# A graph network layer on one core: the norm's square root, reciprocal and shift taken once per step of two groups, and the normalising moved two groups later

## The chip, the core and the metric

The kernel runs on one core of a Trainium2 chip. Its time is the device time of one execution in microseconds (us). It is compared with the kernel before on the same chip; of several runs the median counts.

## The reference

50,000 nodes with 128 features, 25,000 edges sorted by destination. Three graph convolutions, a residual and a layer norm; then one typed convolution (three weight matrices, chosen by edge type, mean over incoming edges), a residual and a second layer norm.

```python
def conv(h, i):
    msg = h[src] * edge_weight[:, None]
    agg = segment_sum(msg, dst, num_segments=N)
    return agg @ W_rel[i] + b_rel[i] + h @ W_root[i]
h = relu(conv(x, 0)); h = relu(conv(h, 1)); h = conv(h, 2)
x = layernorm(x + h)                      # (v - mean) / sqrt(var + eps) over 128 features
msg = sum over g of mask_g * (x[src] @ W[g] + b[g])
x = layernorm(x + relu(segment_sum(msg, dst) / max(deg, 1)))
```

## The kernel before

**Tiling.** Nodes are worked on in groups of 512 (`NG = 4` tiles of 128), two groups to a step: 98 groups, 49 steps (`STEPS`). There are four layers, `l` = 0 to 3. Layers 0 and 1 have no norm. Layer 2 (`l == LAYERS - 1`) ends in the first layer norm, layer 3 (`l == LAYERS`) is the typed convolution and ends in the second. The rows of the first 26 steps (`RES_STEPS`) stay on the chip between layers in `kept`; those of the other 23 go through memory, so in layer 3 their residual is loaded again (`load_residual`, a transfer of 512 KB into the ring `resid`, four steps deep, whose view by tiles is `pre`), and in layer 2 their transposed features come back from `spill` (`load_features`, 512 KB).

**Order.** Nothing is scheduled by a planner. Each engine has its own instruction stream, written as a function `step(m)` that `walk` calls for every step, the middle ones in hardware loops of four steps. Inside a step stands a loop `for b` over the two groups; I call one turn of it a half step, with `g` = 2m + b. An offset says how far behind a piece of work runs: `statistics(l, g.plus(-2))` in half step g works on group g - 2. Engines meet at semaphores only. `DRAIN` extra steps at the end let what runs behind finish.

**The layer norm of a group** passes between two engines:
- VectorE adds the residual (L968 in layer 2; L1027 `residual` in layer 3, for group g - 1), takes four `bn_stats` (L981, group g - 2) and four `bn_aggr` (L992, mean and variance, same group);
- ScalarE takes the square root (L1436, `deviation`, group g - 3);
- VectorE takes the reciprocal (L1000) and -mean times it (L1009, `shift`), both for group g - 3;
- ScalarE normalises four tiles with scale and shift (L1453, `normalise`, group g - 4), and after b = 1 stores the step m - 2 (L1466, 512 KB; in layer 2 to `h`, in layer 3 to the output).

**Layer 3 on VectorE** in one half step: `residual`, then `take_grade` 1 and 2 (L949, masked copies in PSUM that choose the message by type; the second waits for the first's own semaphore), with the reciprocal between them; `placement` (L914, the one-hot matrix that TensorE multiplies by), four `bn_stats`, the shift, four `bn_aggr`. The `bn_aggr` wait for the semaphore of the `bn_stats` ahead of them.

**ScalarE's queue for transfers.** All of ScalarE's transfers go to one queue in program order: the store, the residual's load, in layer 2 the features' load and `plain_rows` (256 KB, L1378), in layer 3 `edge_rows` (264 KB, L1382). In step m the residual of step m + 1 is loaded at the start of b = 0. VectorE uses it in layer 2 at b = 0 of step m + 2, in layer 3 at b = 1 of step m + 1. In layer 3 ScalarE also scales the messages (`scale_rows`, L1363, waits for the second masked copy) and copies the transposed edges (L1351).

## Time and profile before

| | us |
|---|---|
| median of 3 runs | 1457.86 |
| the runs | 1457.24 to 1475.45 |
| profiled execution | 1456.28 |
| its span | 1454.4 |
| busy: PE / VectorE / ScalarE / GpSimd | 1195.4 / 996.4 / 726.3 / 836.5 |

The span is what the profiler recorded from the first to the last instruction; the execution's own time is 1.9 us longer. The busy times are sums over the whole program, whose stages have different limits, so they don't say what bounds any of them. Layer 2's stage runs to about 1051 us, layer 3's steps begin at about 1097 us; between them the first edges of layer 3 are gathered and multiplied.

### The profile page before, as it was taken

Reading aid. Unit: us, or ns where it says so; the run is one execution under the profiler, and the core shown is the slowest. Engines: PE = TensorE matmul, PEld = TensorE weight load, DVE = VectorE, ACT = ScalarE, POOL = GpSimd, SP = SyncE. Lnnn points to the kernel's source line nnn. Section 1 sums busy time; section 2 is a strip of 40 time slices with the busy share of each in tenths; the row PEclk is TensorE's granted clock in tenths of the full one; section 3 lists DMA queues with packets and bytes.
Section 4 is the critical chain, followed back from the end, with each engine's and each line's share of the span. In section 5 each row is a group of like instructions: output and inputs, shape, how many; then the busy total and the mean of one; then the engine's idle time right before and its main releaser. Section 6 shows DMA issues by size and latency. Waiting matters only on the chain.

```text
span 1454.4 us, 34083 instructions
## 1 busy us (share of the span) xinstructions
PE 1195.4 (82%) x6476; PEld 863.5 (59%) x6476; DVE 996.4 (69%) x3893; ACT 726.3 (50%) x1674; POOL 836.5 (58%) x1153
## 2 busy tenths in 40 slices
PE   0699999999669998888478886777569999989994
PEld 0588888788448886666355554555425555545554
DVE  2466665565646564454369997888617999999997
ACT  0244443222124442222148886777724777777776
POOL 5776665661177776661377765563076666665620
PEclk9999999999879999999789998999869999999995
DMA  2699999999668888999689999999625777789996
GB/s 70 175 299 302 302 305 311 359 378 355 232 184 280 279 277 295 375 393 363 227 244 338 343 340 311 363 374 385 222 80 160 211 210 210 210 260 283 288 283 204
DMA packets 293053, 402.99 MB, mean 277 GB/s; under 512 B 43478, under 2 KB 202838, under 8 KB 292970
## 3 DMA queue, kind: packets, MB, share of 16 engines
q10 hardware_dynamic: 87120, 266.66, 49.5%
q1 hardware_dynamic: 180538, 83.68, 21.5%
q0 software_dynamic: 25312, 51.78, 13.1%
q8 instruction: 24, 0.39, 0.1%
q14 instruction: 59, 0.48, 0.1%
HBM read 222.78 MB, written 179.16 MB: 276 GB/s over the span
## 4 chain that ended last, share of the span: by engine, by line
PE 30%; DMA 17%; DVE 15%; issue 14%; ACT 7%; ACTq 4%; POOL 4%; SPq 3%; DVEq 1%; POOLq 0%
PE ps_node L1243 8%; PE ps_node L1234 8%; PE ps_pair L1266 7%; DVE ln_stats L981 6%; DMA feat_t<-spill 5%; ACT kept L1453 4%; POOL gather_ring L639 4%; DMA win<-edge_rows 3%; ACT rows L1453 3%; DVE ps_pair L949 3%; DMA win<-plain_rows 2%; DMA edge_rows<-edge_out 2%; DVE ln_mv L992 2%; PE ps_pair L1211 2%; PE ps_pair L1202 2%
## 5 line engine op out<-in xcount | busy, mean ns | idle before, releaser
L639 POOL DMA_INDIRECT gather_ring<-h,src_ring x588 | 566.8, 964 | 239.5 <-issue 146.0
L1243 PEld LDWEIGHTS ps_node<-place,win 128*128 128x128 f32 x1764 | 289.8, 195 | 196.8 <-issue 177.3
L1243 PE MATMUL ps_node<-place,win 128*128 128x171 f32 (+1 forms) x1764 | 314.6, 314 | 46.5 <-DMA win<-plain_rows 45.5
L1399 ACT ACTIVATE next_t<-ps_node,rel_bt 128x512 f32<-128x512 f32 x294 | 199.9, 680 | 249.1 <-PE ps_node L1243 207.9
L923 DVE TENSOR_SCALAR place<-iota_row,window_node,window_weight 128x171 f32<-128x171 f32 (+1 forms) x882 | 281.3, 374 | 0.4
L962 DVE COPY rows<-ps_pair 128x512 f32<-128x512 f32 x196 | 135.3, 691 | 186.7 <-PE ps_pair L1266 181.6
L1234 PE MATMUL ps_node<-feat_t,root_w 128*128 128x512 f32 x380 | 202.6, 615 | 63.5 <-DMA feat_t<-spill 58.5
L1453 ACT ACTIVATE rows<-resid,ln_shift,ln_rstd 128x128 f32<-128x128 f32 x576 | 235.7, 481 | 24.4 <-issue 23.4
L639 POOL DMA_INDIRECT gather_ring<-in_x,src_ring x196 | 187.8, 958 | 71.5 <-issue 57.0
L1266 PE MATMUL ps_pair<-rel_w,next_t 128*128 128x128 f32 x1568 | 207.0, 275 | 4.2 <-ACT next_t L1399 4.2
L1266 PEld LDWEIGHTS ps_pair<-rel_w,next_t 128*128 128x128 f32 x1568 | 196.6, 191 | 5.6 <-ACT next_t L1399 4.7
L1211 PE MATMUL ps_pair<-typed_w,edge_t 128*128 128x384 f32 x392 | 174.1, 526 | 0.0
L981 DVE BATCH_NORM_STATS2 ln_stats<-resid 128x6 f32<-128x128 f32 x784 | 169.1, 277 | 0.1
L1394 ACT ACTIVATE kept<-ps_node,rel_bt 128x512 f32 (+1 forms) x104 | 71.5, 687 | 194.4 <-PE ps_node L1243 149.8
L1247 PE MATMUL ps_node<-win,place 112*128 112x128 f32 x784 | 121.4, 301 | 29.8 <-DVE place L914 29.6
L1247 PEld LDWEIGHTS ps_node<-win,place 112*128 112x128 f32 x784 | 102.2, 204 | 51.1 <-DVE place L914 31.2
L626 POOL COPY src_ring<-src_tab 128x4 int32 (+1 forms) x196 | 42.3, 216 | 155.8 <-DMA h<-rows 135.9
L949 DVE COPY_PREDICATED ps_pair<-taken,ps_pair 128x256 f32<-128x256 int32 x196 | 83.3, 425 | 50.1 <-PE ps_pair L1213 41.2
L1436 ACT ACTIVATE ln_std<-ln_mv,eps_col 128x4 f32<-128x4 f32 x196 | 57.6, 294 | 112.9 <-DVE ln_mv L992 84.7
L1234 PE MATMUL ps_node<-kept,root_w 128*128 (+1 forms) x208 | 109.6, 609 | 0.8 <-issue 0.8
L968 DVE TENSOR_TENSOR resid<-ps_pair,resid 128x512 f32<-128x512 f32 x98 | 67.3, 687 | 57.3 <-PE ps_pair L1268 49.8
L1234 PEld LDWEIGHTS ps_node<-feat_t,root_w 128*128 128x128 f32 x380 | 58.3, 194 | 72.4 <-issue 29.9
(111 smaller groups left out, 1133.2 us busy)
## 6 DMA issues: line engine op xcount, KB each, us to landing
h<-rows ACTq DMA_DIRECT2D x121, 512.0 KB
win<-plain_rows SPq DMA_DIRECT2D x588, 64.0 KB
edge_rows<-edge_out ACTq DMA_DIRECT2D x98, 264.0 KB
feat_t<-in_x_t ACTq DMA_DIRECT2D x49, 512.0 KB
plain_rows<-gather_ring ACTq DMA_DIRECT2D x98, 256.0 KB
resid<-in_x ACTq DMA_DIRECT2D x49, 512.0 KB
out_x<-rows ACTq DMA_DIRECT2D x49, 512.0 KB
spill<-next_t ACTq DMA_DIRECT2D x46, 512.0 KB
```

The costliest lines, as they stand in the source:

```text
L639: pool.indirect_dma_start(out=gather_ring[:, k.slot(4), j, 0:D], out_offset=None, in_=h_tabs[l][:, :], in_offset=bass.IndirectOffsetOnAxis ...
L923: op = dve.tensor_scalar(place[:, at, lo:hi], iota_row[:, 0:hi - lo], window_node[:, col], window_weight[:, col], ALU.is_equal, ALU.mult)
L949: dve.copy_predicated(typed_rows(h, 0), mask, typed_rows(h, t)).then_inc(s_second if t == 1 else s_third, 1)
L962: dve.tensor_copy(rows[:, m_slot, half, :], ps_rows[g.slot(2)][:, :].rearrange("p (j d) -> p j d", j=NG)).then_inc(s_rows, 1)
L981: op = dve.bn_stats(ln_stats[:, b, j, :], pre[:, step_of(g).slot(4), NG * g.slot(2) + j, :])
L1211: pe.matmul(bank, edge_t[:, k.slot(2), j * P:(j + 1) * P], typed_w[:, :, :].rearrange("p a b -> p (a b)"), start=True, stop=False)
L1234: pe.matmul(bank[:, :], root_w[:, l, :], feats_g, start=True, stop=False)
L1243: op = pe.matmul(bank[:, lo:hi], rows_j[:, 0:D], place_j, start=False, stop=(j == kind.count - 1))
L1247: op = pe.matmul(bank[:, j * D:(j + 1) * D], place_j, rows_j[:, 0:D], start=True, stop=True)
L1266: op = pe.matmul(to, of, rel_w[:, l + 1, :], start=True, stop=True)
L1399: act.activation(next_t[:, g.slot(4), :], ps_node[b][:, :], func, bias=rel_bt[:, l:l + 1]).then_inc(s_next, 1)
L1453: op = act.activation(to, pre[:, m.slot(4), NG * g.slot(2) + j, :], ACT.Identity, bias=ln_shift[:, b, j:j + 1], scale=ln_rstd[:, b, j:j + 1])
```

## The change

The square root, the reciprocal and the shift are made once per step, for the eight tiles of both groups, in place of once per group for four. VectorE makes the reciprocal and the shift of step m - 2 in b = 1 only; ScalarE makes the square root of step m - 2 at the end of b = 0. In layer 3 the first of the four `bn_stats` of b = 0 moves to where the reciprocal stood, between the two masked copies. Groups are normalised in half step g for g - 6, where it was g - 4, and the store is that of step m - 3; ScalarE's walk gets one more step at its end (`NORM_DRAIN = 3`). The load of the residual of step m + 1 moves from the start of b = 0 to the end of b = 1, behind the store. `ln_stats` gets eight slots.

```diff
-                def inverse_deviation(l, g):
-                    if g.outside(NGP):
-                        return
-                    dve.wait_ge(s_lnstd, (l - LAYERS + 1) * NGP + g.n + 1)
-                    dve.reciprocal(ln_rstd[:, g.slot(4), :], ln_std[:, g.slot(4), :]).then_inc(s_rstd, 1)
+                def inverse_deviation(l, m):
+                    if m.outside(STEPS):
+                        return
+                    dve.wait_ge(s_lnstd, (l - LAYERS + 1) * STEPS + m.n + 1)
+                    dve.reciprocal(ln_rstd[:, m.slot(4), :], ln_std[:, m.slot(4), :]).then_inc(s_rstd, 1)
...
                             placement(l, g.plus(1))
+                            if b:
+                                inverse_deviation(l, m.plus(-2))
                             statistics(l, g.plus(-2))
-                            inverse_deviation(l, g.plus(-3))
...
+                            if b:
+                                shift(l, m.plus(-2))
                             moments(l, g.plus(-2))
-                            shift(l, g.plus(-3))
...
-                            inverse_deviation(l, g.plus(-3))
+                            if b:
+                                inverse_deviation(l, m.plus(-2))
+                            else:
+                                statistics(l, g.plus(-2), range(1))
...
-                            statistics(l, g.plus(-2))
-                            shift(l, g.plus(-3))
+                            statistics(l, g.plus(-2), range(NG) if b else range(1, NG))
+                            if b:
+                                shift(l, m.plus(-2))
                             moments(l, g.plus(-2))
...
                             g = first_group(m).plus(b)
-                            deviation(l, g.plus(-3))
                             if l < LAYERS:
                                 features(l, g.plus(-1))
...
                                 load_features(l, m.plus(1))
-                                if l == LAYERS and isinstance(m.n, int) and m.n == RES_STEPS:
-                                    load_residual(l, m)
-                                if not (l < LAYERS and isinstance(m.n, int) and m.n == 0):
-                                    load_residual(l, m.plus(1))
...
-                            normalise(l, g.plus(-4))
+                            normalise(l, g.plus(-6))
...
                             if b and l >= LAYERS - 1:
-                                store(l, m.plus(-2))
+                                store(l, m.plus(-3))
+                                if not (l < LAYERS and isinstance(m.n, int) and m.n == 0):
+                                    load_residual(l, m.plus(1))
                             if not b:
+                                deviation(l, m.plus(-2))
                                 spill_step(l, m.plus(-1))
...
-                    walk(act, step)
+                    walk(act, step, NORM_DRAIN if l >= LAYERS - 1 else DRAIN)
```

How the instructions stand, at two places. VectorE, layer 3, a half step of b = 0 in the loop over the steps from 28 on (`ps_pair1` holds the second half of the messages), from the first masked copy on. Before:

```order
L949 COPY_PREDICATED ps_pair1<-taken,ps_pair1 128x2x128 [waits s_typed_p]
L1000 RECIPROCAL ln_rstd<-ln_std 128x4 [waits s_lnstd]
L949 COPY_PREDICATED ps_pair1<-taken,ps_pair1 128x2x128 [waits s_second]
L914 ISA [waits s_win3,s_node_p]
L914 SCALAR_TENSOR_TENSOR place<-win,third_base,iota_row 112x512
L978 REGISTER_ALU
L979 REGISTER_ALU [waits s_lnsum]
L981 BN_STATS ln_stats<-resid 128x6 [waits s_rows]
L981 BN_STATS ln_stats<-resid 128x6 x3
L1009 SCALAR_TENSOR_TENSOR ln_shift<-ln_mv,ln_rstd 128x4 [waits s_rstd]
L989 REGISTER_ALU
L992 BN_AGGR ln_mv<-ln_stats 128x2 [waits s_ln]
```

And now:

```order
L950 COPY_PREDICATED ps_pair1<-taken,ps_pair1 128x2x128 [waits s_typed_p]
L979 REGISTER_ALU
L983 BN_STATS ln_stats<-resid 128x6 [waits s_lnsum,s_rows]
L950 COPY_PREDICATED ps_pair1<-taken,ps_pair1 128x2x128 [waits s_second]
L915 ISA [waits s_win3,s_node_p]
L915 SCALAR_TENSOR_TENSOR place<-win,third_base,iota_row 112x512
L983 BN_STATS ln_stats<-resid 128x6 x3
L992 REGISTER_ALU
L995 BN_AGGR ln_mv<-ln_stats 128x2 [waits s_ln]
```

One statistics instruction stands where the reciprocal stood, three are left behind the placement, and the moments follow them directly. In b = 1 both old places are filled as before, by instructions of 128x8.

ScalarE, layer 3, the same loop, from the store at the end of b = 1 into the next step. Before:

```order
L1466 ISA [waits s_rows]
L1466 DMA out_x<-rows 128x1024
L1435 REGISTER_ALU
L1436 ACTIVATE ln_std<-ln_mv,eps_col 128x4 [waits s_var]
L1425 ISA
L1427 ISA [waits s_rows]
L1427 DMA resid<-h3 128x1024
L1447 ISA [waits s_shift]
L1453 ACTIVATE rows<-resid,ln_shift,ln_rstd 128x128 [waits s_store1]
```

And now:

```order
L1469 ISA [waits s_rows]
L1469 DMA out_x<-rows 128x1024
L1431 ISA
L1433 ISA [waits s_rows]
L1433 DMA resid<-h3 128x1024
L1450 ISA [waits s_shift]
L1456 ACTIVATE rows<-resid,ln_shift,ln_rstd 128x128 [waits s_store1]
```

The square root that stood between store and load has moved to the end of b = 0. The load behind the store that ends step m was that of step m + 2; now it is that of step m + 1, so each step's residual is asked for almost one step later than before.

## Rows read from the trace of the kernel before

**Rows 1.** Stretches: length, busy PE, PEld, DVE, ACT, POOL, PE clock, DMA share, GB/s.

```profile
750.00:900.00 150.00, 118.36 (x579) 81.28 (x578) 133.10 (x669) 117.96 (x292) 106.39 (x134) 0.97 0.99 331
1110.00:1280.00 170.00, 159.18 (x759) 89.48 (x759) 160.34 (x658) 123.28 (x349) 111.87 (x165) 1.00 0.70 207
1300.00:1400.00 100.00, 94.63 (x451) 53.08 (x449) 94.42 (x394) 75.31 (x211) 59.97 (x95) 1.00 0.93 287
```

**Rows 2.** The store's line (duration ns; first and last start) in 910:1031 and 1300:1397.

```profile
L1466 ACTq DMA_DIRECT2D h<-rows x19: 350/362/395, 912.6 to 1029.1; - x19
...
L1466 ACTq DMA_DIRECT2D out_x<-rows x14: 338/343/356, 1302.2 to 1395.1; - x14
```

**Rows 3.** Timeline, layer 3, VectorE, one half step (start, duration, instruction).

```profile
1207.62 0.69 DVE L1027 SCALAR_TENSOR_TENSOR resid<-ps_node,kept 128x512 f32<-128x512 f32 x1
...
1208.22 0.42 DVE L949 COPY_PREDICATED ps_pair<-taken,ps_pair 128x256 f32<-128x256 int32 x1
...
1208.55 0.17 DVE L1000 RECIPROCAL ln_rstd<-ln_std 128x4 f32<-128x4 f32 x1
1208.79 0.43 DVE L949 COPY_PREDICATED ps_pair<-taken,ps_pair 128x256 f32<-128x256 int32 x1
1209.13 0.75 DVE L914 SCALAR_TENSOR_TENSOR place<-win,third_base,iota_row 112x512 f32<-112x512 f32 x1
...
1209.79 0.86 DVE L981 BATCH_NORM_STATS2 ln_stats<-resid 128x6 f32<-128x128 f32 x4
...
1210.57 0.14 DVE L1009 SCALAR_TENSOR_TENSOR ln_shift<-ln_mv,ln_rstd 128x4 f32<-128x4 f32 x1
1210.80 0.38 DVE L992 BATCH_NORM_AGGREGATE ln_mv<-ln_stats 128x2 f32<-128x6 f32 x4
```

**Rows 4.** Timeline, head of layer 3, VectorE.

```profile
1106.36 1.00 DVE L949 COPY_PREDICATED ps_pair<-taken,ps_pair 128x256 f32<-128x256 int32 x2 [1.29 <-issue]
...
1107.94 0.87 DVE L981 BATCH_NORM_STATS2 ln_stats<-resid 128x6 f32<-128x128 f32 x4
1108.95 0.38 DVE L992 BATCH_NORM_AGGREGATE ln_mv<-ln_stats 128x2 f32<-128x6 f32 x4
```

**Rows 5.** Timeline, layer 3, the first loads of the residual.

```profile
1286.34 0.34 ACTq L1466 DMA_DIRECT2D out_x<-rows  x1
...
1287.18 0.90 ACTq L1427 DMA_DIRECT2D resid<-h  x2
...
1292.25 0.69 DVE L1027 SCALAR_TENSOR_TENSOR resid<-ps_node,resid 128x512 f32<-128x512 f32 x1 [1.57 <-DMA resid<-h]
...
1293.90 0.35 ACTq L1466 DMA_DIRECT2D out_x<-rows  x1
```

**Rows 6.** Timeline, layer 3, VectorE's b = 1 and the store in it.

```profile
1218.32 0.69 DVE L1027 SCALAR_TENSOR_TENSOR resid<-ps_node,kept 128x512 f32<-128x512 f32 x1
...
1221.10 0.34 ACTq L1466 DMA_DIRECT2D out_x<-rows  x1
```

**Rows 7.** Timeline, layer 3, a write of edge rows and who waits for it.

```profile
1203.10 0.34 ACTq L1382 DMA_DIRECT2D edge_rows<-edge_out  x1
...
1205.50 0.20 POOL L650 COPY edge_out<-meta 128x16 f32 x1 [1.53 <-DMA edge_rows<-edge_out]
```

**Rows 8.** Timeline, the end of layer 3.

```profile
1448.20 3.17 ACT L1453 ACTIVATE rows<-resid,ln_shift,ln_rstd 128x128 f32<-128x128 f32 x8
```

**Rows 9.** Timeline, layer 2 after step 25, features' load and TensorE.

```profile
1017.47 0.38 ACTq L1416 DMA_DIRECT2D feat_t<-spill  x1
...
1023.98 1.10 PE L1234 MATMUL ps_node<-feat_t,root_w 128*128 128x512 f32 x2 [1.50 <-DMA feat_t<-spill]
```

**Rows 10.** Timeline, layer 2, ScalarE at b = 0.

```profile
799.65 0.30 ACT L1436 ACTIVATE ln_std<-ln_mv,eps_col 128x4 f32<-128x4 f32 x1 [0.69 <-ACT kept L1453]
799.87 0.69 ACT L1399 ACTIVATE next_t<-ps_node,rel_bt 128x512 f32<-128x512 f32 x1
...
800.68 1.65 ACT L1453 ACTIVATE kept<-resid,ln_shift,ln_rstd 128x128 f32 x4
```

More of the change, by code:

```diff
@@ L56 @@
 DRAIN = 2
-RES_BODIES = 6
-RES_STEPS = DRAIN + RES_BODIES * BODY
-LOOPED = (STEPS - GATHER_LEAD) // BODY
+NORM_DRAIN = 3
+RES_STEPS = 26
 RES_GROUPS = 2 * RES_STEPS
@@ L201, in first_group, with walk @@
     return At(m.i, 2 * m.c, 2 * m.per, m.looped)
-def walk(engine, step):
-    for m in range(DRAIN):
+def walk(engine, step, edge=DRAIN):
+    bodies = (RES_STEPS - edge) // BODY
+    for m in range(edge):
         step(At(0, m, BODY))
-    with engine.Fori(0, RES_BODIES) as i:
+    with engine.Fori(0, bodies) as i:
         for c in range(BODY):
-            step(At(i, DRAIN + c, BODY, True))
-    for m in range(RES_STEPS, RES_STEPS + DRAIN):
-        step(At(RES_BODIES, m - RES_BODIES * BODY, BODY))
-    behind = RES_STEPS + DRAIN - (RES_BODIES + 1) * BODY
-    with engine.Fori(RES_BODIES + 1, LOOPED) as i:
+            step(At(i, edge + c, BODY, True))
+    first = RES_STEPS + edge
+    for m in range(edge + bodies * BODY, first):
+        step(At(m // BODY, m % BODY, BODY))
+    bodies = (STEPS - GATHER_LEAD - first) // BODY
+    with engine.Fori(first // BODY, first // BODY + bodies) as i:
         for c in range(BODY):
-            step(At(i, behind + c, BODY))
-    for m in range(LOOPED * BODY + behind, STEPS + DRAIN):
+            step(At(i, first % BODY + c, BODY))
+    for m in range(first + bodies * BODY, STEPS + edge):
         step(At(m // BODY, m % BODY, BODY))
@@ L970, in rows_out, with statistics @@
                                           pre[:, m.slot(4), half, :], ALU.add).then_inc(s_lnsum, 1)
-                def statistics(l, g):
+                def statistics(l, g, tiles=range(NG)):
                     if g.outside(NGP):
@@ L976, in statistics @@
                     q = (l - LAYERS + 1) * NGP + g.n
-                    b = g.slot(4)
-                    dve.wait_ge(s_lnsum, nth(q))
-                    dve.wait_ge(s_rows, nth(l * NGP + g.n, 4))
-                    for j in range(NG):
-                        op = dve.bn_stats(ln_stats[:, b, j, :], pre[:, step_of(g).slot(4), NG * g.slot(2) + j, :])
-                    op.then_inc(s_ln, 1)
+                    if tiles[0] == 0:
+                        dve.wait_ge(s_lnsum, nth(q))
+                        dve.wait_ge(s_rows, nth(l * NGP + g.n, 8))
+                        dve.sem_inc(s_idle, 1)
+                    for j in tiles:
+                        op = dve.bn_stats(ln_stats[:, g.slot(8), j, :],
+                                          pre[:, step_of(g).slot(4), NG * g.slot(2) + j, :])
+                    if tiles[-1] == NG - 1:
+                        op.then_inc(s_ln, 1)
                 def moments(l, g):
@@ L987, in moments @@
                         return
-                    b = g.slot(4)
                     dve.wait_ge(s_ln, (l - LAYERS + 1) * NGP + g.n + 1)
```

42 lines of the change are left out of this document (18 added, 24 removed).

## The prediction

> **What bounds the kernel now.** I read the times of the stages first, then the instructions of one half step in order of time. A half step is one turn of the inner loop over b (one group of 512 nodes); b = 0 and b = 1 make a step, and a stage has 49 steps. Only two stages hold the lines that change: layer 2 (about 740 to 1051 us) and the typed layer, which I call layer 3 (about 1097 to 1454 us). Three stretches of them stand in [rows 1]. In layer 3 VectorE is busy 160.3 of 170 us while the DMA engines are at 0.70; after step 25, where the residual is no longer on the chip, VectorE is still at 94.4 of 100, but the DMA share is 0.93. In layer 2 ScalarE is busy 118 of 150 us with the DMA engines at 0.99. The stores, one per step, give the period of a step: 13 intervals between 1302.2 and 1395.1 are 7.15 us each, and 18 between 912.6 and 1029.1 are 6.47 us each [rows 2].
>
> VectorE's half step in layer 3 is a closed row [rows 3]: sum 1207.62, first mask copy 1208.22, reciprocal 1208.55, second mask copy 1208.79, placement 1209.13, four statistics 1209.79, shift 1210.57, moments 1210.80. Three such halves take 1218.32 - 1207.62 = 10.70 us [rows 3, 6], so 3.57 a half and 7.13 a step.
>
> **The change on VectorE in layer 3.** Per step one reciprocal and one shift go. From start to start they take 0.24 us (1208.55 to 1208.79) and 0.23 us (1210.57 to 1210.80) [rows 3]. But both stand where VectorE would wait for itself. At the head of the layer the same instructions run without them [rows 4]: two mask copies take 1.00 us together, so with 0.42 for one the second starts 0.58 after the first; with the reciprocal between them it is 1208.79 - 1208.22 = 0.57. Statistics to moments with nothing between is 1108.95 - 1107.94 = 1.01; with the shift it is 1210.80 - 1209.79 = 1.01. So taking the two away brings nothing by itself. What brings something is the one statistics instruction that b = 0 puts between the mask copies: it leaves the row of four, where each costs 0.20 us (the shift starts 0.78 after the first of the four), and sits in the gap where the reciprocal was. The double-width reciprocal and shift of b = 1 stay in their gaps. So P0, the step that VectorE allows, is 7.13 - 0.20 = 6.93 us. Bounds: 0 (the statistics instruction, 0.1 us longer than the reciprocal, pushes the second mask copy by as much) and -0.47 (third rival). Steps 1 to 25 need no load of the residual: 25 x -0.20 = **-5.0 us** (-12 to 0).
>
> The Trainium skill says otherwise on one point: VectorE: DVE Perf Modes, section Rules for kernel authors, has it that chained operations are to be cut in number and that their semaphores cost nothing. By it each instruction removed would give back its own time. Rows 3 and 4 speak against it, since the same 0.57 and 1.01 us pass with and without the extra instruction.
>
> **The residual's load in layer 3 from step 26 on.** This is where I expect the time to go. Before, ScalarE issues the load of step m+1 at the start of step m; now it stands at the end of b = 1 of step m, right behind the store of 512 KB on the same queue. VectorE needs it for the sum at b = 1 of step m+1. In b = 1 the store is issued 1221.10 - 1218.32 = 2.78 us after VectorE begins the half [rows 6]. How long a load behind a store takes is seen once, at step 26 [rows 5]: store issued 1286.34, load 1287.18, and VectorE, idle for 1.57 us for this load alone, starts at 1292.25. That is 5.91 us from the store's issue to the data, L. The data is due one step after the half's start, 6.93; it comes at 2.78 + 5.91 = 8.69. A late VectorE does not move ScalarE's edge copy and normalising (they wait for TensorE and for shifts long done), so by d us late, the store comes only 2.78 - d after VectorE's start, down to 1293.90 - 1292.25 = 1.65 [rows 5]. The step is then P = 2.78 - d + L with d = P - P0, so P = (2.78 + L + P0) / 2 = (2.78 + 5.91 + 6.93) / 2 = 7.81 us against 7.15 before. Steps 26 to 43 still have edge work: 18 x 0.66 = **+12 us**. For L the ends are 4.75 and 7.0. Low: the edge rows' write of 264 KB lands 2.4 us after its issue (1203.10 to 1205.50) [rows 7], and the other 0.78 MB of store and load at the 331 GB/s of [rows 1] is 2.35 us more. High: a load behind a store in the crowded layer 2, 1017.47 to 1023.98 [rows 9], 6.5 us and the store's lead of 0.5. I take 5.91, the same two transfers on the same queue in this stage. With the ends P is 7.23 and 8.36, +1.5 and +22 us. The last five steps have lighter steps and the same loads: +2 (0 to +4).
>
> The Trainium skill, DMA: Bandwidth & Descriptors, section Anatomy of one DMA — SWDGE (gpsimd) path, fits a transfer by 2.0 us and its bytes at 436 GB/s. An estimate from that page for both transfers is 4.4 us, though for another issuing path; the sum would then have P = 7.06 and -2 us for these 18 steps. The row at step 26 shows 5.91.
>
> **The two ends.** Groups are normalised two places later, so when the last moments are done, two more groups are left to ScalarE. Eight activations in a row, two groups, take 3.17 us [rows 8]. Nothing hides this in layer 3, the store of the output follows; at the end of layer 2 the gathers of the next layer wait for the stores. 2 x 3.2 = **+6.4 us** (+4 to +7).
>
> **Layer 2.** ScalarE's row of b = 0 [rows 10]: square root 799.65, features 799.87, normalising 800.68, with the load's issue between the last two. The change takes one square root per step away (0.22 from its start to the next) and takes the load's issue from between features and normalising (0.81 apart with it, the features alone 0.67), but puts it behind the store, where ScalarE has run dry, at the 0.36 of an issue [rows 2] plus its decoding. That is -0.22 - 0.2 + 0.4, about 0: for 25 steps **-1 us** (-5 to +6). The load is needed by VectorE a full step later, so it has 5 us and more, and VectorE may fall behind ScalarE by about a half step here before anyone waits. From step 26 on, the features come back from memory too, and TensorE waits for them: issued 1017.47, TensorE begins 1023.98 [rows 9]. The residual's 512 KB now goes ahead of them in the queue. At 331 GB/s that is 1.6 us; it only counts where the queue isn't full anyway, and the period is then half of what the chain of two steps gains: between 0 and 0.6 us a step. I take 0.2: 20 x 0.2 = **+4 us** (0 to +12).
>
> **The sum.** -5.0 + 12 + 2 + 6.4 - 1 + 4 = +18.4 us on the profiled execution's 1456.3 us (span 1454.4 and 1.9 around it) is 1474.7; the median of the runs, 1457.9, lies 1.6 higher, so **1476 us**. About 2% (29 us) is what a measurement of this kernel can tell from no change.
>
> **Rivals.** *The loads are nearly in time.* With L = 4.75 the sum is -5 + 1.5 + 0 + 6.4 - 1 + 0 = +2, so 1460 us (1452 to 1463). For it: VectorE waits for only one load in all of layer 3 now; against it: even then the data comes 0.6 us late. *The queue is crowded and everything late, the slower side.* One mechanism: the load of the residual shares the queue with a store that was just issued, and with L = 7.0 VectorE stands in each of the 18 steps; with the features behind it in layer 2: -5 + 22 + 4 + 6.4 + 6 + 12 = +45, so 1503 us (1488 to 1510). It passes 2% from L of about 6.5 on. For it: DMA shares of 0.93 and 0.99; against it: a slower step leaves the queue more room. *Every instruction removed gives its own time back* (the skill's rule above, too): P0 = 7.13 - 0.47 = 6.66; with L = 4.75, P = 7.10 and -1 us for 18 steps, and 25 x -0.47 = -12: -12 - 1 + 6.4 - 1 = -8, so 1450 us. Against it stand [rows 3, 4].
>
> **How the numbers follow.** Forecast (late loads, 1463 to 1488) 0.55; loads in time 0.23; everything late 0.18; own time back 0.04. The range 1454 to 1494 holds the forecast, most of the second case and the near part of the third. Faster by over 2% would need under 1429: 0.03, beyond the third rival's price. Slower by over 2% is from 1487 on: the crowded case and the forecast's upper edge, 0.20. Within 2%: 0.77.
>
> **What the profile after would show.** Layer 3 before the store of step 25: steps of about 6.9 us, and second mask copies still 0.57 behind the first ones in b = 0. From step 26 on: VectorE's sum at b = 1 idle for the load of the residual by 0.5 to 1.2 us in each step, and stores 7.6 to 8.1 us apart. A load's issue right behind each store. Some 3 us more between the last moments and the last store, twice. In layer 2 TensorE's waits for the features longer. I would be wrong if no such idle time shows (the loads land in under 4.2 us from the store's issue), if the statistics instruction delays the mask copy, or if layer 2, whose DMA engines are full, reorders itself for better or worse by more than 0.3 us a step.

## The result and the profile after

| | before | changed |
|---|---|---|
| median, us | 1460.55 | 1499.27 |
| runs | 1457.24 to 1475.45 | 1489.85 to 1503.19 |
| profiled execution | 1456.28 | 1497.32 |
| its span | 1454.4 | 1495.6 |
| TensorE's granted clock, mean | 0.947 | 0.929 |

The changed kernel is slower: ratio 1.0234, 95% interval 1.0188 to 1.0280, four runs of each (the two medians alone give 1.0265). That it is slower is clear of noise; whether by more than 2% is not. The time lies above the forecast and above the range (1454 to 1494), near the 1503 of the rival with the crowded queue.

**Where the 41.0 us of the two profiled executions lie.** VectorE's residual sums (L969 in layer 2, L1029 in layer 3) have the same count in both traces, so the same sum can be set against itself: "late by" is its start after minus its start before.

| up to | late by, us | this part | predicted |
|---|---|---|---|
| first sum of layer 3 (layers 0 to 2, and the end of layer 2) | 16.1 | +16.1 | -1 + 4 + 3.2 |
| first sum of step 26 | 10.2 | -5.9 | -5.0 |
| first sum of step 44 | 36.1 | +25.9 | +12 |
| last sum | 38.5 | +2.3 | +2 |
| last store | 41.1 | +2.6 | +3.2 |

Three of five parts came out as worked out. Layer 2 and steps 26 to 43 of layer 3 hold the rest, 10 and 14 us more than forecast. Of the 16.1 us, 1.9 are there at layer 2's first sum, before any changed instruction has run.

**The three stretches** that answer to [rows 1] (length, busy PE, PEld, VectorE, ScalarE, GpSimd, TensorE's clock, DMA share, GB/s):

```profile
750.00:900.00 150.00, 115.23 (x565) 79.91 (x564) 129.47 (x616) 108.37 (x263) 105.86 (x132) 0.98 0.98 323
1125.00:1295.00 170.00, 163.05 (x783) 92.25 (x783) 160.84 (x627) 117.29 (x324) 112.28 (x169) 1.00 0.71 212
1310.00:1410.00 100.00, 88.14 (x351) 49.33 (x350) 76.31 (x295) 56.04 (x154) 52.96 (x81) 0.84 0.75 231
```

The middle one is as before. In the last, VectorE fell from 94.4 to 76.3 of 100 us and the DMA share from 0.93 to 0.75: taken over the whole stretch, no engine is busy as much as before, so engines wait for each other. TensorE's clock fell from 1.00 to 0.84. The store's line, in layer 2 and in layer 3 after step 25, answers to [rows 2]:

```profile
L1469 ACTq DMA_DIRECT2D h<-rows x19: 350/367/397, 922.2 to 1048.2; - x19
L1469 ACTq DMA_DIRECT2D out_x<-rows x17: 338/343/356, 1304.3 to 1444.3; - x17
```

That is (1048.2 - 922.2) / 18 = 7.00 us a step in layer 2 after step 25 where it was 6.47, and 140.0 / 16 = 8.75 where it was 7.15.

**VectorE's row in layer 3**, kept part, a half step b = 0 and most of b = 1 (answers to [rows 3, 6]):

```profile
1227.76 0.69 DVE L1029 SCALAR_TENSOR_TENSOR resid<-ps_node,kept 128x512 f32<-128x512 f32 x1
1228.36 0.42 DVE L950 COPY_PREDICATED ps_pair<-taken,ps_pair 128x256 f32<-128x256 int32 x1
1228.69 0.28 DVE L983 BATCH_NORM_STATS2 ln_stats<-resid 128x6 f32<-128x128 f32 x1
1228.93 0.43 DVE L950 COPY_PREDICATED ps_pair<-taken,ps_pair 128x256 f32<-128x256 int32 x1
1229.26 0.75 DVE L915 SCALAR_TENSOR_TENSOR place<-win,third_base,iota_row 112x512 f32<-112x512 f32 x1
1229.93 0.68 DVE L983 BATCH_NORM_STATS2 ln_stats<-resid 128x6 f32<-128x128 f32 x3
1230.75 0.38 DVE L995 BATCH_NORM_AGGREGATE ln_mv<-ln_stats 128x2 f32<-128x6 f32 x4
1231.14 0.69 DVE L1029 SCALAR_TENSOR_TENSOR resid<-ps_node,kept 128x512 f32<-128x512 f32 x1
...
1233.31 0.87 DVE L983 BATCH_NORM_STATS2 ln_stats<-resid 128x6 f32<-128x128 f32 x4
1234.10 0.15 DVE L1011 SCALAR_TENSOR_TENSOR ln_shift<-ln_mv,ln_rstd 128x8 f32<-128x8 f32 x1
1234.33 0.38 DVE L995 BATCH_NORM_AGGREGATE ln_mv<-ln_stats 128x2 f32<-128x6 f32 x4
1234.71 0.69 DVE L1029 SCALAR_TENSOR_TENSOR resid<-ps_node,kept 128x512 f32<-128x512 f32 x1
```

The second mask copy still starts 0.57 us behind the first, now with a statistics instruction between them. The half with it takes 3.38 us, the other 3.57 as before: 6.95 a step, 0.2 less than the 7.13 of [rows 3, 6].

**The steps that lost.** Four steps of layer 3 take 10 to 12 us. One of them, all engines, changed kernel (start, duration, instruction; in brackets the idle time before it and who ended it):

```profile
1327.94 0.69 DVE L1029 SCALAR_TENSOR_TENSOR resid<-ps_node,resid 128x512 f32<-128x512 f32 x1 [2.14 <-DMA resid<-h]
...
1330.25 2.08 PE L1253 MATMUL ps_node<-win,place 112*128 112x128 f32 x8 [1.90 <-DVE place L915]
...
1336.19 0.43 DVE L950 COPY_PREDICATED ps_pair<-taken,ps_pair 128x256 f32<-128x256 int32 x1 [0.68 <-PE ps_pair L1219]
...
1339.03 0.60 ACT L1357 ACTIVATE edge_t<-ps_edge_t 128x512 f32<-128x512 f32 x1 [5.00 <-PE ps_edge_t L1194]
...
1341.45 1.16 PE L1253 MATMUL ps_node<-win,place 112*128 112x128 f32 x8
1341.67 0.43 DVE L950 COPY_PREDICATED ps_pair<-taken,ps_pair 128x256 f32<-128x256 int32 x1 [1.91 <-PE ps_pair L1219]
```

It is a chain of four. The load is 2.14 us late; so VectorE's sum, mask copies and placement are; so TensorE stands 1.90 us; and then the same eight matmuls (L1253) take 2.08 us instead of 1.16. The stretches show why:

```profile
1326.00:1330.00 4.00, 2.35 (x10) 0.84 (x7) 2.02 (x5) 2.45 (x7) 0.80 (x2) 0.97 0.71 197
1330.00:1339.00 9.00, 8.75 (x27) 5.94 (x28) 7.97 (x35) 2.76 (x9) 5.51 (x11) 0.50 0.64 203
1339.00:1348.00 9.00, 9.00 (x38) 4.28 (x37) 4.37 (x18) 6.69 (x19) 3.19 (x4) 0.94 0.80 242
```

For 9 us the granted clock is 0.50, the lower of its two levels (1.2 GHz), with TensorE busy 8.75 of 9 us: it is now the engine that everyone waits for. After it, the load of the next step has had time, VectorE waits for TensorE instead, and the same begins again. VectorE's three largest waits from step 26 to the edge work's end, 1302.6 to 1456 us (in total, how often, the longest); the others sum to 1.0 us:

```profile
DVE resid L1029 <- DMA resid<-h: 17.7, 10, 2.6
DVE ps_pair L950 <- PE ps_pair L1219: 7.9, 6, 2.3
DVE resid L1029 <- ACT rows L1456: 3.3, 1, 3.3
```

The third is a wait for the load too. The sum waits for two things, its load and the normalising of the group eight back, which ScalarE had done by 1351.9, three half steps before; the view names the normalising (of a later group) that happened to end at that moment. The load's last part landed at 1364.60:

```profile
1358.08 0.34 ACTq L1469 DMA_DIRECT2D out_x<-rows  x1
1358.66 0.37 ACTq L1433 DMA_DIRECT2D resid<-h  x1
...
1364.70 0.69 DVE L1029 SCALAR_TENSOR_TENSOR resid<-ps_node,resid 128x512 f32<-128x512 f32 x1 [3.33 <-ACT rows L1456]
```

So the sum waits 21.1 us for its load, in eleven waits; the first of them, 1.0 us, ends with step 26's first sum.

### The profile page after: what moved, and what is told of

Its sections match the earlier page's. It is cut to its first block, busy times and chain, and to the rows that moved or that the text cites. A ratio compares the mean times of both kernels' runs of the same rounds, so it can differ in the third digit from the quotient of the medians.

```text
span 1495.6 us, 33703 instructions
## 1 busy us (share of the span) xinstructions
PE 1214.2 (81%) x6476; PEld 878.0 (59%) x6476; DVE 985.0 (66%) x3697; ACT 702.6 (47%) x1576; POOL 838.0 (56%) x1153
## 4 chain that ended last, share of the span: by engine, by line
PE 32%; DMA 24%; issue 11%; DVE 10%; ACT 8%; ACTq 4%; POOL 4%; SPq 3%; DVEq 1%; POOLq 0%
DMA feat_t<-spill 10%; PE ps_node L1240 9%; PE ps_node L1249 8%; PE ps_pair L1272 7%; ACT rows L1456 4%; DMA resid<-h 4%; POOL gather_ring L640 4%; DVE ln_stats L983 3%; DMA win<-edge_rows 3%; ACT kept L1456 3%; PE ps_pair L1217 2%; DMA edge_rows<-edge_out 2%; DVE ps_pair L950 2%; DVE place L915 2%; SPq L543 2%
## 5 line engine op out<-in xcount | busy, mean ns | idle before, releaser
L1249 PE MATMUL ps_node<-place,win 128*128 128x171 f32 (+1 forms) x1764 | 317.9, 317 | 47.2 <-DMA win<-plain_rows 43.6
L1240 PE MATMUL ps_node<-feat_t,root_w 128*128 128x512 f32 x380 | 205.6, 623 | 70.6 <-DMA feat_t<-spill 66.5
L1217 PE MATMUL ps_pair<-typed_w,edge_t 128*128 128x384 f32 x392 | 181.9, 547 | 0.0
L1253 PE MATMUL ps_node<-win,place 112*128 112x128 f32 x784 | 127.2, 311 | 37.2 <-DVE place L915 37.2
L1253 PEld LDWEIGHTS ps_node<-win,place 112*128 112x128 f32 x784 | 107.2, 212 | 58.2 <-DVE place L915 30.2
L1357 ACT ACTIVATE edge_t<-ps_edge_t 128x512 f32<-128x512 f32 x98 | 58.5, 597 | 139.3 <-PE ps_edge_t L1194 106.6
L969 DVE TENSOR_TENSOR resid<-ps_pair,resid 128x512 f32<-128x512 f32 x98 | 66.3, 677 | 70.4 <-PE ps_pair L1274 58.4
```

The lines of the kernel that those rows point to most:

```text
L1217: pe.matmul(bank, edge_t[:, k.slot(2), j * P:(j + 1) * P], typed_w[:, :, :].rearrange("p a b -> p (a b)"), start=True, stop=False)
L1240: pe.matmul(bank[:, :], root_w[:, l, :], feats_g, start=True, stop=False)
L1249: op = pe.matmul(bank[:, lo:hi], rows_j[:, 0:D], place_j, start=False, stop=(j == kind.count - 1))
L1253: op = pe.matmul(bank[:, j * D:(j + 1) * D], place_j, rows_j[:, 0:D], start=True, stop=True)
```

## The experiments

All ratios are to the kernel before, measured in the same rounds; its median was 1465.3 (e1 to e4), 1458.3 (e5 to e8) and 1464.3 us (e9 to e11), so medians of different sets are compared by their ratios. The theory I began with: the load that was moved behind the store is late, and its waits bring TensorE's clock down. Rivals: the later normalising itself; a clock that falls for its own reasons; a queue without room.

**e1_own_ring: the load early again in layer 3.** Before, a slot of `resid` was free again in time for a load at b = 0; with normalising two places later it isn't. Layer 3 leaves `feat_t` and `next_t` unused, so their 16 KB per partition serve as a ring for the loads alone; sums go to `resid` as ever.

```diff
+        own = [feat_t slots 0 and 1] + [next_t halves 0 and 1]
...
-                        other = sums
+                        other = own[m.slot(4)][:, GD * g.slot(2):GD * g.slot(2) + GD]
...
                                 load_features(l, m.plus(1))
+                                if l == LAYERS:
+                                    load_residual(l, m.plus(1))
```

> The changed kernel, but in layer 3 the residual's rows are loaded into a ring of their own (the space of the feature and transposed rings, which layer 3 does not use), so that the load can stand at the start of the first half step again, as in the kernel before. Layer 2 is left as changed. Theory (the load that was moved behind the store is late, VectorE stands, and TensorE, idle behind it, falls to its lower clock): the 25 us that steps 26 to 43 of layer 3 lost go, and 1499 becomes about 1473; no wait of the residual sum for its load in layer 3; the stores of those steps 7.0 us apart; TensorE's granted clock between 1300 and 1400 us back from 0.88 to 1.00. Rival 1 (normalising two places later is itself what costs, by its rings and its place on ScalarE): 1495 to 1500, the stores stay 8 us apart. Rival 2 (TensorE's clock falls at every fourth step for a reason of its own, such as the turn of the loop): the waits for the load go, some 10 us, but the four steps of 11 us stay: about 1488.

Measured: 1460.6 us (10 runs), ratio 0.9996 (0.9955 to 1.0038). Not one residual sum waits for a load from step 26 on, the clock stays at the upper level, and no step takes 11 us:

```profile
1305.00:1405.00 100.00, 96.76 (x460) 54.19 (x460) 95.00 (x375) 72.41 (x203) 60.90 (x94) 1.00 0.94 293
```

The steps are 6.90 us (1297.60 to 1421.82, 18 of them) against 8.54 in the changed kernel (1302.49 to 1456.15). 18 x 1.64 = 29.5 us hung on the place of one load. Rivals 1 and 2 fall for layer 3: the later normalising and the loop are still there. The queue has room for the load as well, if it is asked for early: the DMA share is back at 0.94. It came out 12 us better than I expected; 4 us of that is the gain of 0.2 a step that steps 26 to 43 now have too, and some 6 us are a difference between two executions of the same layer 2 (see e7).

**e2_load_ahead: the load ahead of the store.**

```diff
                             normalise(l, g.plus(-6))
+                            if b and not (l < LAYERS and isinstance(m.n, int) and m.n == 0):
+                                load_residual(l, m.plus(1))
...
                                 store(l, m.plus(-3))
-                                if not (l < LAYERS and isinstance(m.n, int) and m.n == 0):
-                                    load_residual(l, m.plus(1))
```

> The changed kernel with one line moved: the residual's load of the next step stands directly behind the normalising of the second half step, ahead of the scaling and of the store, instead of behind both. In both layers. Theory: the load is issued 0.9 us sooner and no longer shares its start with the store of 512 KB before it, so that the time from the place of issue to the data falls from 5.2 us to about 3.5; the waits of 0.5 to 2.1 us of the sum at every step shrink to under 0.5 us: 1470 to 1482. Rival 1 (the later normalising): no change, 1495 to 1500. Rival 3 (the queue has no room left and whatever stands on it comes late): the store is late instead, the normalising waits for it, and 1490 to 1500 stays.

Measured: 1485.9 us, ratio 1.0168 (1.0092 to 1.0244), between theory and rival. Steps 26 to 43 cost 8.0 us over the kernel before instead of 25.9, the waits for the load are 10.8 us instead of 19.8 in 1300 to 1440 us, and the clock there is 0.98:

```profile
DVE resid L1029 <- DMA resid<-h: 10.8, 13, 2.8
```

Layer 2 did not gain: at layer 3's first sum the kernel is 15.2 us late, the changed one 16.1. So a start 0.9 us sooner does not take layer 2's loss away.

**e3_before_late: the load late, nothing else.** The kernel before with `load_residual(l, m.plus(1))` behind `store(l, m.plus(-2))`.

```diff
-                                if not (l < LAYERS and isinstance(m.n, int) and m.n == 0):
-                                    load_residual(l, m.plus(1))
...
                                 store(l, m.plus(-2))
+                                if not (l < LAYERS and isinstance(m.n, int) and m.n == 0):
+                                    load_residual(l, m.plus(1))
```

> The kernel before, with nothing changed but the place of the residual's load: from the start of the first half step to the end of the second, behind the store, as in the changed kernel. Square root, reciprocal, shift and normalising as before. Theory: it has the cost of the late load alone, in layer 3's steps 26 to 43 some 20 us (its steps are 7.16 and not 6.96 us long, so that each wait is 0.2 us shorter than in the changed kernel), and some of the 10 us of layer 2: 1480 to 1492. Rival 1 (the later normalising): 1458 to 1463. If layer 2 alone is spared here, its loss comes from the normalising and not from the load.

Measured: 1499.8 us, ratio 1.0245 (1.0178 to 1.0312): as large a loss as the change's, from this one line. That is 8 to 20 us more than I expected of it. The size is the same, the places are not: e8 finds some 26 us of it in layer 2, where the changed kernel loses half as much. (Its profiled execution took 1529.5 us, 30 more than the median, so its stretches are not compared here.)

**e4_place_only: everything but the merging.** The kernel before with normalising for g - 6, the store of m - 3, the late load and eight slots; square root, reciprocal and shift for each group.

```diff
-                            normalise(l, g.plus(-4))
+                            normalise(l, g.plus(-6))
...
-                                store(l, m.plus(-2))
+                                store(l, m.plus(-3))
+                                if not (l < LAYERS and isinstance(m.n, int) and m.n == 0):
+                                    load_residual(l, m.plus(1))
```

> The kernel before with the later normalising (group g-6 instead of g-4, the store of step m-3 instead of m-2, the load at the end of the second half step, rings of eight groups for the statistics), but with square root, reciprocal and shift for each group as before and the statistics in one piece: everything of the change but the merging. Theory: it is as slow as the changed kernel or up to 5 us slower, since layer 3's gain of 0.2 us a step is missing: 1499 to 1506. If the merging is what costs in layer 2 (one wait for both groups' moments, shifts that come in pairs): 1485 to 1492.

Measured: 1510.3 us, ratio 1.0349 (1.0269 to 1.0428), 11 us over the changed kernel by the medians, 17 by the ratios. So the merging does not cost but is worth 11 to 17 us, most of it in layer 2, where this kernel is 28.4 us late at layer 3's first sum and the changed one 16.1. In layer 3 the two come out alike for opposite reasons: without the merging no 5.9 us are gained in the kept steps, but steps 26 to 43 lose 11.9 us and not 25.9, with a clock of 0.97 between 1330 and 1430 us. My reading, not tested apart, is that a step of 7.16 us leaves the same load 0.2 us more time.

**e5_dose_each and e6_dose_pairs: does a stall cost itself, or more?** To e1_own_ring, which has no late load, useless work on VectorE is added ahead of the first sum of a step from step 26 on.

```diff
+                            if b and not m.kept:                    # e6: and m.slot(2)
+                                for j in range(5):                  # e6: 10
+                                    dve.bn_stats(dose[:, j, :], iota_row[:, 0:D])
                             residual(g.plus(-1))
```

> The kernel of e1_own_ring (no late load in layer 3), to which VectorE is given useless work ahead of the first residual sum of every step from 26 on: 5 statistics instructions of a constant into a scratch tile, 5 x 0.20 = 1.0 us, 25 times. It puts the mean delay of the changed kernel (17.7 us of waits for the load in 17 steps) back without any load. Theory of the clock (it is the length of TensorE's idle gap that costs the clock, and short gaps cost only themselves): 1461 plus 24 = 1485, steps of 7.9 us, TensorE's granted clock between 1300 and 1400 us stays at 1.00. If any delay of that size takes the clock: 1490 and more, with single steps of 10 us and over. If VectorE has slack in these steps: under 1480.

> As e5_dose_each, but 10 statistics instructions in every second step from 26 on (2.0 us, 12 times), the form that the waits of the changed kernel have (about 2 us in every second step, none between). The sum of the useless work is 24 us, as in e5_dose_each. Theory: TensorE's clock falls after gaps of 2 us, and the steps behind them take 3 us more a few times, as the changed kernel's four steps of 11 to 12 us: 1461 + 24 + 10 = 1495, granted clock between 1300 and 1400 us about 0.9. Rival (the clock in the changed kernel fell for another reason, such as what the transfers do): 1485 as e5_dose_each, clock 1.00.

Measured: 1483.8 us (ratio 1.0189, 1.0134 to 1.0245) and 1494.2 us (1.0262, 1.0206 to 1.0317). The intervals overlap, the traces do not. In doses of 1.0 us TensorE's gaps are 0.3 to 0.9 us and the clock holds:

```profile
1300.00:1400.00 100.00, 86.91 (x413) 48.77 (x413) 95.63 (x400) 64.21 (x178) 60.27 (x91) 1.00 0.83 266
```

In doses of 2.0 us, half as many, the clock falls to 0.50 behind a gap of 1.51 us, and VectorE then stands for TensorE (e6_dose_pairs):

```profile
1307.72 1.81 PE L1259 MATMUL ps_node<-win,place 112*128 112x128 f32 x8 [1.51 <-DVE place L918]
...
1319.32 0.43 DVE L953 COPY_PREDICATED ps_pair<-taken,ps_pair 128x256 f32<-128x256 int32 x1 [2.29 <-PE ps_pair L1225]
```

```profile
1300.00:1400.00 100.00, 92.03 (x390) 51.74 (x389) 91.20 (x376) 61.05 (x169) 54.05 (x85) 0.88 0.79 248
...
1310.00:1315.00 5.00, 5.00 (x14) 2.53 (x13) 4.61 (x17) 1.08 (x4) 2.83 (x3) 0.50 0.69 228
1345.00:1350.00 5.00, 5.00 (x17) 3.45 (x17) 4.79 (x19) 0.81 (x3) 3.77 (x7) 0.50 0.57 190
```

Steps 26 to 43 take 124.2 us in e1_own_ring, 140.3 in e5_dose_each (16.1 more for 18.0 us of doses) and 146.0 in e6_dose_pairs (21.8 more for the same 18.0). No late load is part of this, so rival 2's other reasons are not needed: a stall on VectorE is enough, if it comes in one piece. Not every dose of 2 us does it: up to 1440 us the clock falls to 0.50 twice, and in stretches of 5 us to 0.66 and 0.75 once each.

**e7_mixed: layer 2 as before, layer 3 changed.** e1_own_ring with the old per-group square root, reciprocal, shift, normalising (g - 4), store (m - 2) and load in layer 2.

```diff
-                            normalise(l, g.plus(-6))
+                            normalise(l, g.plus(-6 if l == LAYERS else -4))
...
+                            if l == LAYERS - 1:
+                                deviation_group(g.plus(-3))
```

> Layer 2 as in the kernel before (square root, reciprocal, shift, normalising, store and load), layer 3 as in e1_own_ring: merged, normalised two places later, its loads in a ring of their own and issued at the start of the step. Theory: layer 3 keeps its gain of 0.2 us a step over 43 steps, 8 us, and pays some 3 us at its end; layer 2 costs nothing more: 4 to 6 us under the kernel before, ratio 0.996, and under e1_own_ring by what the change costs in layer 2 (5 to 12 us by the profiles, which differ by 6 us there between kernels with the same layer 2). Rival (the differences in layer 2 are only the spread of executions): the same as e1_own_ring, ratio 1.00 to it.

Measured: 1453.8 us (12 runs), ratio 0.9975 (0.9944 to 1.0006). Its last sum is 6.3 us earlier than in the kernel before, its end 3.6: the gain of 0.2 a step in all of layer 3, less the end. At layer 3's first sum it is late by 0.9 us; the four kernels that have the changed layer 2 are late there by 12.7 on average. By these profiles, one of each kernel, the change costs about 12 us up to there. The times of e1 and e7, which differ in layer 2 alone, do not confirm a size: their ratios are 0.0021 apart, 3 us, where each interval reaches 4 to 6 us either way. Where the four lose it, by VectorE's sums:

| late by, us | layer 2's first sum | first sum of its step 26 | its last sum | layer 3's first sum |
|---|---|---|---|---|
| changed | 1.9 | 2.0 | 13.1 | 16.1 |
| e1_own_ring | 1.5 | 3.2 | 6.6 | 10.3 |
| e5_dose_each | 1.5 | 1.0 | 12.3 | 12.7 |
| e6_dose_pairs | 0.4 | -0.4 | 8.6 | 11.5 |
| mean | 1.3 | 1.4 | 10.2 | 12.7 |
| e7_mixed | -2.4 | -1.6 | 1.0 | 0.9 |

Steps 0 to 25 cost 0.1 net (groups 12 to 48 lose 3.6, and the changeover to the steps through memory gives it back, for a reason I have not found), steps 26 to 48 cost 8.7, the end 2.5. In steps 26 to 48 TensorE waits longer for the features, which now stand behind the residual in the queue (before, 901 to 1046 us; changed, 903 to 1059 us):

```profile
PE ps_node L1234 <- DMA feat_t<-spill: 31.9, 19, 2.8
PE ps_node L1240 <- DMA feat_t<-spill: 42.2, 17, 4.4
```

TensorE's granted clock between 910 and 1050 us is lower as well, 0.95 before and 0.90 in the changed kernel; e1, with the smallest loss, has 0.95. What the wait and what the clock costs was not measured apart.

**e8_late_in_2: the late load in layer 2 only**, else the kernel before.

```diff
                                 store(l, m.plus(-2))
+                                if l < LAYERS and not (isinstance(m.n, int) and m.n == 0):
+                                    load_residual(l, m.plus(1))
```

> The kernel before with the residual's load behind the store in layer 2 alone; in layer 3 it stays at the start of the step. e3_before_late, with the load late in both layers, was 35 us slower than the kernel before. Theory: most of that is layer 3 (17 steps of 1.5 us = 25 us), and here 5 to 12 us are left: ratio 1.003 to 1.008. Rival (in the kernel before's order it is layer 2, whose queue also carries the features and the edges, that suffers most from the late load): 20 us and more, ratio above 1.013.

Measured: 1485.8 us, ratio 1.0179 (1.0134 to 1.0224): the rival is right. 15 us are lost in the kept steps alone (groups 12 to 48: 6.45 us a step against 5.76). ScalarE's timeline there:

```profile
808.12 1.64 ACT L1453 ACTIVATE kept<-resid,ln_shift,ln_rstd 128x128 f32 x4
809.95 0.34 ACTq L1466 DMA_DIRECT2D h<-kept  x1
810.54 0.36 ACTq L1427 DMA_DIRECT2D resid<-in_x  x1
811.01 0.30 ACT L1436 ACTIVATE ln_std<-ln_mv,eps_col 128x4 f32<-128x4 f32 x1 [1.25 <-issue]
```

Before, ScalarE stands 0.69 us at this place [rows 10], for the store; with two starts in a row it is 1.25. And VectorE now waits for the data: `resid<-in_x`, 15.2 us in 12 waits between 740 and 900 us. Two possible costs at one place, so the next runs part them.

**e9_extra_issue, e10_load_covered, e11_own_and_covered.** e9: the kernel before, with only a start of a 64-byte transfer behind the store. e10: the kernel before, with only the data late: load of step m, not m + 1, at the old place, where an activation covers its start. e11: that same place in the changed kernel, with e1's ring.

```diff
 e9                              store(l, m.plus(-2))
+                                if l < LAYERS and not m.outside(STEPS):
+                                    act.dma_start(extra[0:1, bass.ds(16 * m.n, 16)], x[0:1, 0:16])
...
 e10, e11                        load_features(l, m.plus(1))
+                                if l == LAYERS:
+                                    load_residual(l, m.plus(1))
+                                elif not (isinstance(m.n, int) and m.n < 2):
+                                    load_residual(l, m)
```

> The kernel before, all loads where they were; in layer 2 alone ScalarE starts one more transfer behind the store of every step, of 64 bytes from DRAM into a spare tile that nobody reads. It has the place of the late load on ScalarE, without its data being late and without its 512 KB. In e8_late_in_2 ScalarE stood 1.25 us at that place instead of 0.65 (the store and the load are started one behind the other, while no activation is queued ahead of them to run meanwhile), and 49 times 0.6 is 29 us, as much as the 27 us that it was slower. Theory (in layer 2 it is the start of the load on ScalarE that costs, not its data): 15 us in the first 26 steps, 15 to 27 us in all, ratio 1.010 to 1.018. Rival (the data come late): no more than 3 us, ratio 1.000 to 1.002.

> The kernel before with layer 2's residual load issued one step later, but at its old place among ScalarE's instructions: the start of the first half step, now for the step itself and not for the next one, behind the activation of the features, which runs meanwhile. Its data are asked for some 0.7 us later than in e8_late_in_2, its start is covered. Layer 3 as before. Theory (the start costs): most of e8_late_in_2's 27 us go, 1 to 8 us over the kernel before. Rival (late data): it is as slow as e8_late_in_2 or slower, 25 to 35 us over the kernel before, with waits of the residual sum for its load of 1 to 2 us.

> e1_own_ring (the changed kernel, its layer 3 loads in a ring of their own and early) with layer 2's load at the start of the first half step, for the step itself, behind the activation of the features, instead of behind the store: half an activation later, its start covered. Theory (the start costs): layer 2 gets back part of the 7 us that the changed kernel's layer 2 cost by e1_own_ring against e7_mixed: 1454 to 1458. Rival (late data): 1461 to 1470.

| | median | ratio (95%) | layer 2, kept, us a step |
|---|---|---|---|
| before (e9 to e11's rounds) | 1464.3 | 1 | 5.76 |
| e8 start bare, data late | 1485.8 | 1.0179 (1.0134 to 1.0224) | 6.45 |
| e9 start bare, data in time | 1489.2 | 1.0175 (1.0111 to 1.0240) | 6.47 |
| e10 start covered, data late | 1484.6 | 1.0156 (1.0075 to 1.0237) | 6.52 |
| e1 changed layer 2, start bare, data late | 1460.6 | 0.9996 (0.9955 to 1.0038) | 6.00 |
| e11 changed layer 2, start covered, data late | 1448.3 | 0.9895 (0.9850 to 0.9939) | 5.75 |

(The last column is a sum's distance from group 12 to group 48, over 18; the three other profiles with the changed layer 2 have 5.92 to 5.96.) Excerpts from two timelines of ScalarE, of e9_extra_issue and e11_own_and_covered:

```profile
811.19 0.37 ACTq L1468 DMA_DIRECT2D h<-kept  x1
811.67 0.55 ACTq L1523 DMA_DIRECT2D extra<-in_x  x1
812.33 0.30 ACT L1438 ACTIVATE ln_std<-ln_mv,eps_col 128x4 f32<-128x4 f32 x1 [1.33 <-issue]
```

```profile
814.54 0.34 ACTq L1476 DMA_DIRECT2D h<-kept  x1
815.08 0.69 ACT L1407 ACTIVATE next_t<-ps_node,rel_bt 128x512 f32<-128x512 f32 x1 [0.73 <-ACT kept L1463]
815.31 0.39 ACTq L1440 DMA_DIRECT2D resid<-in_x  x1
```

In the old order either half of the move costs as much as both: e9 shows that a bare start of 64 bytes costs 0.7 us a step, e10 that late data do too, and they don't add. My theory for e10 (mostly the start) is refuted; e9's rival is too. In the old order the square root at the start of a half step needs moments that VectorE takes at the end of the half step before, and all of ScalarE's work stands behind it, so a late VectorE holds ScalarE at once. Between 740 and 900 us in e10_load_covered ScalarE's largest wait is this one, which the kernel before does not have there at all:

```profile
ACT ln_std L1436 <- DVE ln_mv L992: 32.1, 37, 2.3
```

In the changed order late data cost no more than the merging saves (5.75 against 5.76; a changed layer 2 with its data in time was not run): the merged square root stands at the end of b = 0, a half step behind the moments it needs, and the normalising uses shifts that are a half step old or more. VectorE has room to be late. What is left up to step 25 is the bare start, 0.25 us a step in e1 against e11. From step 26 on e11 also changes the order of the queue: the features go ahead of the residual again. TensorE waits 28.3 us for them there in place of e1's 38.6, and VectorE 21.4 for the residual in place of 1.7, so the queue still makes someone late: e11 loses 5.2 us in these steps, e1 3.4. Of the 8.9 us between their two profiled executions, 5.6 are there at layer 3's first sum; the other 3.3 come in layer 3, whose code is the same, and are not explained. The wait of TensorE in e11_own_and_covered, 900 to 1050 us:

```profile
PE ps_node L1242 <- DMA feat_t<-spill: 28.3, 17, 3.6
```

The Trainium skill, Trainium Kernel Development and Optimization, section Key Constraints, says that issuing transfers from several engines saves only the sequencer's issue time. No run here moves a start to another engine; what a start takes on ScalarE the rows show, 1.33 us of standing with two against 0.69 with one.

## Why the prediction was wrong, point by point

- **Layer 3, steps 1 to 25, -5.0**: right, in size and in reason. -5.9 measured, a step of 6.95 for 6.93. That the reciprocal and the shift stood in gaps, and a statistics instruction in their place is what gains, is seen in the row above. By the rule on the number of chained operations (the Trainium skill, VectorE: DVE Perf Modes, section Rules for kernel authors) each instruction taken away would have given its time back; the third rival's 6.66 us a step stands for that, and the trace does not agree: 6.95.
- **L = 5.91**: right. Ten waits of the sum give store's start to data: 5.14, 6.98, 5.94, 6.83, 5.69, 5.20, 6.17, 5.46, 6.29 and 5.14 us, 5.88 on average (5.95 with the 6.62 of the eleventh). The row at step 26 that gave 5.91 holds two loads in a row, so it was not quite the same case; that it fits so well is partly luck.
- **Steps 26 to 43, "18 x 0.66 = +12 us"**: the step that failed. It measured +25.9. A single load was as late as forecast; what the sum left out is what a late VectorE does to TensorE. Against e1_own_ring's 6.90 a step of 8.54 us has 1.64 more, 29.5 us in 18 steps, where the sum had 0.88 and 15.8. Of the 29.5, the waits for the load are 20.1 and the mask copies' waits for a TensorE at the lower clock 7.9; the rest are small. The prediction spread the lateness evenly, 0.88 in every step. In truth it comes in ten pieces of 0.5 to 3.3 us, seven of them of 2 us or more, and e5 and e6 show that pieces of that size are what costs the clock. Why the waits for the load sum to 4 us more than the formula's was not tested; with e1's early load they go, and the low clock with them.
- **Crowded queue, everything late (1503)**: nearest in its number, not by its mechanism. L was not 7.0, and the DMA share fell to 0.75 rather than staying full.
- **Layer 2, -1 + 4 (and 3.2 for the end)**: too small, about 12 us by four profiles and 16.1 in this execution. The term for steps 26 to 48 is the one that was mis-sized: for its +4 (0 to +12) the four profiles have 8.7 on average and this one 11.2, with TensorE's waits for the features at 42.2 us where they were 31.9. The mechanism was the one forecast. The -1 of steps 0 to 25 was near (+0.1), but by two misses that cancel: the start "behind the store, where ScalarE has run dry, at the 0.36 of an issue" was set at 0.4 us and a saved start elsewhere was to pay half of it, while it had been covered where it stood, and bare it takes 0.6 us of ScalarE and 0.25 of a step; the changeover at step 26 gave that back. "VectorE may fall behind ScalarE by about a half step here before anyone waits" fits the changed order (e11) and not the old one (e10).
- **The two ends, 2 x 3.2**: last sum to last store 7.92 us before and 10.57 after, +2.65. Layer 2's last sum to layer 3's first grew by 2.5 on average.
- **The direction and the 2%**: it was slower, by 2.3% (1.9 to 2.8), where the prediction had 0.77 on less than 2% either way and 0.20 on more.

## What to carry to other kernels

Moving a load to free its slot later moves two things: when its data come, and under what its start is hidden. Price both, the start by what the issuing engine has queued at the new place (nothing, here). And where an engine's stall reaches TensorE, price the stall by its pieces: 1 us in every step cost no more than itself, 2 us in every second one cost the clock as well. And a load that is moved ahead of another on a full queue makes that other late. If a later consumer keeps a ring slot busy, look for another buffer that the stage leaves idle before moving the load: e1's ring and e11's order kept the change's gain and made it 1.05% faster than the kernel before, where it had been 2.3% slower.

## What the runs showed of the hardware

- TensorE's granted clock went to its lower level behind idle gaps of 1.2 to 2.7 us: 1.90, 1.18, 2.68 and 1.99 in the changed kernel's steps 26 to 43, 1.51 to 1.61 in e6. It did not go behind each gap of that size: behind the 1.68 us below it stayed at 1.00, and so behind 1.92 at 1437 us. Gaps of 0.3 to 0.9 us (e5) left it alone. After the fall shown above it stayed at 0.50 for 1330 to 1340 us, with TensorE busy 9.75 of the 10 us.

```profile
1313.61 1.16 PE L1253 MATMUL ps_node<-win,place 112*128 112x128 f32 x8 [1.68 <-DVE place L915]
```

```profile
1312.00:1316.00 4.00, 2.39 (x12) 1.58 (x13) 3.79 (x16) 2.26 (x7) 1.77 (x4) 1.00 0.66 200
```

The Trainium skill, TensorE: Matmul & The Clock Gate, section HAM oscillation — how this bites in real kernels, describes the same see-saw of a wait for transfers and slow matmuls behind it. The trace agrees, 2.14 us of late load and then 8 matmuls in 2.08 for 1.16 us, though the waits there are longer, about 3 to 5 us.

- A second transfer's start behind ScalarE's first lengthened the time without an activation by about 0.6 us where none was queued ahead of it (0.69 to 1.25 and 1.33), for 512 KB (0.36 in the row, and 0.59 from start to start) as for 64 bytes (0.55).
- Executions that run the same instructions up to layer 3 differ there by up to 6 us (16.1, 10.3, 12.7 and 11.5 us late). The one that lost least had the higher clock in layer 2's second half (0.95 in 910 to 1050 us, the others 0.89 to 0.91); which of the two follows from the other is not shown. One profile is not enough for a term of that size.
